# Types counted by ScalarE, the first bias add moved early, the third normalise split, and S(0) put ahead of T(1) and G(1)

## The edit

- The check for types: instead of 4 passes of GpSimd over `adj`, followed by 16 matmuls of TensorE that add up the upper halves of their output, ScalarE makes 4 activations (Relu) with an accumulator, and TensorE one small matmul.
- GpSimd's `add_bias(0)`, x(0) + bo, stands first instead of behind the coefficients of supertile 3.
- The scales of the GCN and output weights, and the statistics of supertiles 1 and 2, come earlier in VectorE's list; the output weight is split in three parts.
- h(1) is normalised by ScalarE (2 tiles) and VectorE (2 tiles) instead of by ScalarE (4 tiles).
- VectorE's part of the third normalise is cut into `shared_high_parts` and `shared_low_parts`, with `attention_high(1)` and a G(1) low part between them.
- S(0) stands before T(1) on TensorE, and the softmax of 0 before the evictions of T(1) and G(1) on the others.

```diff
@@ GpSimd
-            pool.wait_ge(h_ready, 2 * KT)
-            pool.wait_ge(adj_loaded, 16)
-            types_excess(0)
-            types_excess(1)
-            pool.wait_ge(weight_scales_ready, 1)
-            pool.wait_ge(adj_rest_loaded, 16)
-            types_excess(2)
-            types_excess(3)
+            pool.wait_ge(bo_loaded, 16)
+            add_bias(0)
             main_coefficients(1)
+            pool.wait_ge(h_ready, 2 * KT * 2)
             make_bias(0)
             make_bias(1)
             main_coefficients(2)
...
             main_coefficients(3)
             token_low(2)
-            add_bias(0)
@@ ScalarE
+            def types_above(n):
+                act.wait_ge(adj_loaded if n < 2 else adj_rest_loaded, 16)
+                piece = adj_all.rearrange("p t j -> p (t j)")[:, n * QUARTER:(n + 1) * QUARTER]
+                nc.scalar.activation(type_scratch[n], piece, ACT.Relu, bias=const_all[:, 2, 0:1], scale=0.5 / EDGE,
+                                     accum_out=type_sum[:, n:n + 1]).then_inc(type_sums, 1)
...
-            act.wait_ge(pair_bias_made, 1)
-            g_high_part(0, 0)
-            g_whole(0)
+            act.wait_ge(consts_made, 1)
+            for n in range(4):
+                types_above(n)
             for c in range(DC):
                 gcn_high_part(c)
...
             hg_high_part(0, 0)
-            act.wait_ge(wo_scale_ready, 1)
-            nc.scalar.activation(wo_hi[:, :, :], wo_raw[:, :, :], ACT.Copy,
-                                 scale=scale[:, SC_WO:SC_WO + 1]).then_inc(wo_high, 1)
-            for k in range(1, KT):
-                hg_high_part(0, k)
-            early_normalise(1, range(KT))
+            wo_high_part(0)
+            hg_high_part(0, 1)
+            early_normalise(1, range(0, EARLY_WIDE))
+            hg_high_part(0, 2)
+            wo_high_part(1)
+            wo_high_part(2)
+            hg_high_part(0, 3)
...
             def second_round():
+                move_scores(0)
                 for c in range(DC):
                     early_high_part(1, c)
-                move_scores(0)
+                exponentials(0)
                 g_high_part(1, 0)
                 g_whole(0)
-                exponentials(0)
@@ VectorE
+            statistics(2)
             for c in range(DC):
                 g_low_part(0, c)
             dve.wait_ge(pair_bias_made, 3)
             rows_and_low(0, 0)
...
+            early_normalise(1, range(EARLY_WIDE, KT))
+            rows_and_low(0, 2)
+            rows_and_low(0, DC)
...
             def second_round():
-                for c in range(DC):
-                    early_low_part(1, c)
+                wo_low_part(0)
+                wo_low_part(1)
                 dve.wait_ge(bias_made, 2)
                 masked_scores(0)
+                for c in range(DC):
+                    early_low_part(1, c)
+                wo_low_part(2)
+                third_mean_made()
+                attention(0, prev=False)
+                g_low_part(1, 0)
                 statistics(3)
-                g_low_part(1, 0)
-                attention(0, prev=False)
                 g_low_part(1, 1)
-                third_mean_made()
+                shared_high_parts(2)
                 attention_high(1, prev2=False)
                 g_low_part(1, 2)
-                shared_normalise(2)
+                shared_low_parts(2)
                 aggregated(1)
@@ TensorE
-            pe.wait_ge(consts_made, 1)
-            pe.wait_ge(pairs_copied, 2)
-            for n in range(4):
-                pe.wait_ge(type_excess, n + 1)
-                for piece in range(0, QUARTER, 512):
-                    tops = excess[n][:, piece:piece + 512].bitcast(f16).rearrange("p (n two) -> p n two", two=2)[:, :, 1]
-                    last = nc.tensor.matmul(bank[7][0:1, :], ones16[:, :], tops, start=(n == 0 and piece == 0),
-                                            stop=(n == 3 and piece == QUARTER - 512))
-            last.then_inc(type_row, 1)
...
-            early_transposes(1)
             pe.wait_ge(g_split, DC)
             scores_of(0, 0)
+            early_transposes(1)
```

More of the change, by code:

```diff
@@ L80, in gnn_layer_program @@
         norm_top = sb("norm_top", [1, 2])
+        type_sum = sb("type_sum", [P, 4])
         type_top = sb("type_top", [1, 1])
@@ L83, in gnn_layer_program @@
         peak_bits = sb("peak_bits", [P, 3], i32)
-        ones16 = sb("ones16", [P, 1], f16)
         has_types = sb("has_types", [P, 1], i32)
@@ L159, in gnn_layer_program @@
         QUARTER = HALF * S // 2
-        excess = [x_all[:, NSUP - n, :, :].rearrange("p k d -> p (k d)")[:, 0:QUARTER] for n in (9, 8, 6, 5)]
+        type_scratch = [x_all[:, NSUP - n, :, :].rearrange("p k d -> p (k d)")[:, 0:QUARTER] for n in (9, 8, 6, 5)]
         ty_x, ty_h, ty_hT_flat, ty_misc = (x_all[:, NSUP - 8 + n, :, :].rearrange("p k d -> p (k d)")
@@ L211, in gnn_layer_program @@
             w_transposed w_copied pq_projected q_copied m_done norm_made
-            x1_loaded top_step h_shared bound_ready bound_wide norm_rows norms_top norms_wide type_excess type_row type_step wo_scale_ready scale_step weight_scales_ready
+            x1_loaded top_step h_shared bound_ready bound_wide norm_rows norms_top norms_wide type_sums type_row type_step wo_scale_ready scale_step weight_scales_ready
             m_scale_ready m_high m_split gw_high gw_split gw_vector wo_high wo_split
@@ L224, in gnn_layer_program @@
          ones_made, w_transposed, w_copied, pq_projected, q_copied, m_done, norm_made,
-         x1_loaded, top_step, h_shared, bound_ready, bound_wide, norm_rows, norms_top, norms_wide, type_excess, type_row, type_step, wo_scale_ready, scale_step, weight_scales_ready,
+         x1_loaded, top_step, h_shared, bound_ready, bound_wide, norm_rows, norms_top, norms_wide, type_sums, type_row, type_step, wo_scale_ready, scale_step, weight_scales_ready,
          m_scale_ready, m_high, m_split, gw_high, gw_split, gw_vector, wo_high, wo_split,
@@ L381, in _ @@
             for n, value in enumerate(const_values.values()):
-                nc.gpsimd.memset(const_all[:, n, :], value)
-            ins = nc.gpsimd.memset(ones16[:, :], 1.0)
+                ins = nc.gpsimd.memset(const_all[:, n, :], value)
             ins.then_inc(consts_made, 1)
@@ L387, in _ @@
             nc.gpsimd.tensor_copy(ident16[:, :], ident[:, :]).then_inc(ident16_made, 1)
-            def types_excess(n):
-                piece = adj_all.rearrange("p t j -> p (t j)")[:, n * QUARTER:(n + 1) * QUARTER]
-                nc.gpsimd.tensor_scalar(excess[n], piece, -float(EDGE), 0.0, ALU.add, ALU.max).then_inc(type_excess, 1)
             def make_bias(n):
-                pool.wait_ge(type_excess, 2 * n + 2)
+                pool.wait_ge(type_sums, 2 * n + 2)
                 half = slice(n * HALF, (n + 1) * HALF)
@@ L399, in make_bias, with add_bias @@
                                         ALU.add, ALU.mult).then_inc(bias_made, 1)
-            pool.wait_ge(h_ready, 2 * KT)
-            pool.wait_ge(adj_loaded, 16)
-            types_excess(0)
-            types_excess(1)
-            pool.wait_ge(weight_scales_ready, 1)
-            pool.wait_ge(adj_rest_loaded, 16)
-            types_excess(2)
-            types_excess(3)
+            def add_bias(s):
+                pool.wait_ge(h_ready, 2 * KT * (s + 1))
+                nc.gpsimd.tensor_tensor(x_all[:, s, :, :], x_all[:, s, :, :],
+                                        bo_all[:, :, :].broadcast_to([P, KT, D]),
+                                        ALU.add).then_inc(x_biased, 1)
+            pool.wait_ge(bo_loaded, 16)
+            add_bias(0)
             main_coefficients(1)
+            pool.wait_ge(h_ready, 2 * KT * 2)
             make_bias(0)
@@ L419, in _ @@
                 pool.wait_ge(ty_free, NSUP + 1)
-            pool.wait_ge(bo_loaded, 16)
             def token_low(s):
@@ L429, in token_low @@
                                         ALU.subtract).then_inc(h_split, 1)
[L431 to L436, removed]
             def iteration(s, nxt=True, nxt2=True):
@@ L500, in gcn_high_part, with wo_high_part @@
                                      scale=scale[:, SC_GCN:SC_GCN + 1]).then_inc(gw_high, 1)
+            def types_above(n):
[3 more added lines that the diff above has]
+                                     accum_out=type_sum[:, n:n + 1]).then_inc(type_sums, 1)
+            def wo_high_part(c):
+                act.wait_ge(wo_scale_ready, 1)
+                nc.scalar.activation(wo_hi[:, c, :], wo_raw[:, c, :], ACT.Copy,
+                                     scale=scale[:, SC_WO:SC_WO + 1]).then_inc(wo_high, 1)
             def gcn_norm():
@@ L570, in _ @@
                                  scale=scale[:, SC_M:SC_M + 1]).then_inc(gw_high, 1)
-            for c in range(1, DC):
+            act.wait_ge(pair_bias_made, 1)
+            for c in range(DC):
                 g_high_part(0, c)
@@ L683, in statistics, with second_statistics @@
```

(90 more changed lines are left out.)

## The computation

```python
h = jnp.maximum(_layernorm(x, axis=-1), 0.0)
adj = dep_type_matrix != 0
dep_emb = dep_emb_table[dep_type_matrix]
hi_t = einsum('bid,de->bie', h, W1_w[:HID])[:, :, None, :] + einsum('bijd,de->bije', dep_emb, W1_w[HID:]) + W1_b
hj_t = einsum('bjd,de->bje', h, W2_w[:HID])[:, None, :, :] + einsum('bijd,de->bije', dep_emb, W2_w[HID:]) + W2_b
relevance = jnp.sum(hi_t * hj_t, axis=-1)
A = jax.nn.softmax(jnp.where(adj, relevance, NEG), axis=2)
h_syn = relu(einsum('bij,bjd->bid', A, h) @ gcn_w + gcn_b)
x = x + h_syn @ Wo_w + Wo_b
```

## The kernel as it stood

| | before |
|---|---|
| time, median of 3 runs | 383.42 us (381.75 to 383.49) |
| the profiled execution | 383.2 us, its span 381.3 us |
| TensorE matmul (PE) busy | 361.4 us, 95% of the span |
| VectorE (DVE) busy | 268.4 us, 70% |
| ScalarE (ACT) busy | 270.2 us, 71% |
| GpSimd (POOL) busy | 192.0 us, 50% |
| mean granted TensorE clock | 0.982 |

### Profiler output for the unedited kernel

One profiled execution on the slowest core, in us unless ns is written; L12 is line 12 of the kernel. 1 busy time (PEld: TensorE's weight loads), 2 busy tenths in 40 slices (PEclk: granted clock), 3 DMA queues, 4 the chain that ended last, 5 costly groups with the idle time before them and its releaser, 6 DMA issues.

```text
span 381.3 us, 9507 instructions
## 1 busy us (share of the span) xinstructions
PE 361.4 (95%) x3150; PEld 227.6 (60%) x3150; DVE 268.4 (70%) x663; ACT 270.2 (71%) x572; POOL 192.0 (50%) x353
## 2 busy tenths in 40 slices
PE   8998495799999999999999999999999999999986
PEld 8674263556566665656575756666565657575654
DVE  1779388758677777859595867777776949567674
ACT  3546368197887878787969788787878786974733
POOL 2089868028282836565473728283746556390000
PEclk9999889699999999999999999999999999999999
DMA  7961420556383947655565748393755644444143
GB/s 232 345 190 74 92 79 2 112 168 135 85 249 83 239 91 194 134 172 119 158 145 136 180 96 234 83 247 83 219 111 181 125 121 92 140 89 130 37 117 134
DMA packets 82216, 53.88 MB, mean 141 GB/s; under 512 B 45666, under 2 KB 82148, under 8 KB 82196
## 3 DMA queue, kind: packets, MB, share of 16 engines
q1 hardware_dynamic: 81488, 53.22, 53.7%
q0 software_dynamic: 64, 0.20, 0.3%
q10 hardware_dynamic: 644, 0.20, 0.2%
HBM read 17.44 MB, written 12.58 MB: 79 GB/s over the span
## 4 chain that ended last, share of the span: by engine, by line
PE 85%; POOL 5%; DVE 4%; ACT 2%; issue 2%; DVEq 0%; ACTq 0%; POOLq 0%
PE bank L1105 23%; PE bank L1106 22%; PE bank L1107 22%; PE bank L1199 6%; POOL x_all L392 3%; PE bank L1350 3%; PE bank L1345 3%; PE bank L1117 2%; DVE h_parts L1040 1%; PE bank L1149 1%; PE bank L1316 1%; POOL root_sq L346 1%; ACT h_tok L490 1%; PE bank L1140 1%; PE bank L1415 1%
## 5 line engine op out<-in xcount | busy, mean ns | idle before, releaser
L428 POOL TENSOR_TENSOR h_parts<-h_tok,h_parts 128x1536 f16<-128x1536 f32 (+1 forms) x14 | 42.0, 2999 | 98.1 <-ACT h_parts L481 98.1
L1105 PE MATMUL bank<-gw_hi,hT 128*128 128x385 f16 x192 | 63.6, 331 | 7.6 <-DVE hg_lo L771 6.4
L1107 PE MATMUL bank<-gw_hi,hT 128*128 128x385 f16 x192 | 63.3, 330 | 0.0
L1106 PE MATMUL bank<-gw_lo,hT 128*128 128x385 f16 x192 | 63.2, 329 | 0.0
L1105 PE MATMUL bank<-wo_hi,z_hi 128*128 128x384 f16 x180 | 58.8, 327 | 0.0
L1106 PE MATMUL bank<-wo_lo,z_hi 128*128 128x384 f16 x180 | 58.7, 326 | 0.0
L1107 PE MATMUL bank<-wo_hi,z_lo 128*128 128x384 f16 x180 | 58.7, 326 | 0.0
L434 POOL TENSOR_TENSOR x_all<-x_all,bo_all 128x1536 f32 (+1 forms) x16 | 55.2, 3453 | 0.0
L1105 PE MATMUL bank<-hT,m_hi 128*128 128x512 f16 x144 | 54.8, 381 | 0.0
L1106 PE MATMUL bank<-hT,m_hi 128*128 128x512 f16 x144 | 54.7, 380 | 0.0
L1107 PE MATMUL bank<-hT,m_lo 128*128 128x512 f16 x144 | 54.6, 379 | 0.0
(11 more groups left out here) (161 smaller groups left out, 695.7 us busy)
## 6 DMA issues: line engine op xcount, KB each, us to landing
x_all<-in_x_dram SPq DMA_DIRECT2D x16, 768.0 KB, 6.2
out_dram<-x_all SPq DMA_DIRECT2D x15, 768.0 KB, 4.0
hg_parts<-hg_lo SPq DMA_DIRECT2D x32, 192.0 KB, 3.3
hg_parts<-hg_hi SPq DMA_DIRECT2D x32, 192.0 KB, 3.6
x_all<-in_L_gnn_W_w_dram SPq DMA_DIRECT2D x2, 576.0 KB, 5.1
out_dram<-x_all SPq DMA_DIRECT2D x4, 192.0 KB, 1.9
gcn_raw<-in_L_gnn_gcn_w_dram SPq DMA_DIRECT2D x1, 576.0 KB, 10.7
x_all<-in_L_gnn_Wo_w_dram SPq DMA_DIRECT2D x1, 576.0 KB, 11.3
```

Source lines behind the costliest of these rows:

```text
L428: nc.gpsimd.tensor_tensor(h_parts[:, tiles, 1, :], h_tok[:, tiles, :], h_parts[:, tiles, 0, :], ALU.subtract).then_inc(h_split, 1)
L1105: nc.tensor.matmul(dst, lh, rh, start=(c == 0), stop=False)
L1106: nc.tensor.matmul(dst, lh, rl, start=False, stop=False)
L1107: last = nc.tensor.matmul(dst, ll, rh, start=False, stop=(c == DC - 1))
```

## A guess before measuring

TensorE, without a gap worth naming from about 80 us, was taken to set the end. Gains of 7.2 + 5.5 + 1.4 = 14.1 us, less 0.7 for small new waits, gave 13.4 us: 370.0 us, range 366.0 to 376.0.

## Timing with the edit

Faster: a run takes 3.1% less time than it did.

| | before | after |
|---|---|---|
| time, median | 382.97 us (4 runs) | 370.87 us (370.26 to 371.25, 4 runs) |
| the profiled execution's span | 381.3 us | 368.8 us |
| mean granted TensorE clock | 0.982 | 0.995 |

The ratio is 0.9687, with a 95% interval of 0.9658 to 0.9716: 3.1% faster, about 12 us.

The account below looks back on a forecast made before the run.

Parts of the forecast that it names:

- The two waits: TensorE idle before 80 us: 5.62 us before T(1), for h(1); 6.44 us before supertile 1's last hg tile, for a low part.
- the second of my two terms: Wait before the last hg tile of supertile 1: about 5.5 of 6.44 us go, plus about 1.4 us of clock.
- The idle time: About 5.5 us of TensorE's 6.44 us wait before the last hg tile of supertile 1 would go.
- The clock term: The hg tile behind the second wait, run at the full clock, saves about 1.4 us more.
- The first term: G(1) starts near 43.4 us instead of 50.6, with GpSimd freed of the types passes: 7.2 us gained.
- the way to end slower: ScalarE's types delay GCN weights and G(0)'s evictions, softmax idles TensorE, VectorE and GpSimd still collide: near 386 us; slower 0.02.
- The third part: Softmax in front of T(1)'s evictions leaves TensorE idle and at the slow clock for longer; part of ending near 386 us.
- small waits: Small new waits in the round give perhaps 0.7 us of the gain back.

## Afterwards

### Why the prediction was right

I said that TensorE stood still twice ahead of 80 us and set the end from there on, and forecast 370.0 us, as the sum of an earlier first product and a wait that goes. Measured were 370.87 us, from 382.97. All of the gain lies ahead of O(1), the output product of the second supertile (supertile 1), which began at 61.7 us instead of 74.6. The two waits and their direction were right; that the number came so close is in part luck, as the errors of the two terms have opposite signs.

These rows of the kernel before bear the main cause (timeline; VectorE's two high parts one by one, then GpSimd's token_low, the low parts of two tiles of h(2)):

```profile
61.56 1.80 DVE L1040 TENSOR_SCALAR h_parts<-h_tok,third_mul 128x384 f16<-128x384 f32 x1
63.28 3.57 DVE L1040 TENSOR_SCALAR h_parts<-h_tok,third_mul 128x384 f16<-128x384 f32 x1
...
61.44 1.71 POOL L428 TENSOR_TENSOR h_parts<-h_tok,h_parts 128x768 f16<-128x768 f32 x1 [0.49 <-ACT h_parts L481]
```

Point by point:

- **The main cause of the outcome**, which I had as the second of my two terms: VectorE's part of the third normalise (the tokens of supertile 2) no longer runs into GpSimd. Before, its two high parts took 5.29 us, because they fell on GpSimd's token_low (61.44 to 63.15 us) and x(0)+bo (63.10 to 66.63 us); the low part of hg(1), supertile 1's product with the GCN weight, stood behind them in its list, and TensorE waited 6.44 us for it. With nothing changed but where the high and low parts stand in VectorE's list, the high parts took 0.74 us, TensorE's wait 0.5 us, and the kernel 374.4 us: 8.0 of the 12 us.
- **Its size** I had as 5.5 us of idle time and 1.4 us of clock, 6.9 us. Measured were 7.9 us between the first matmul of hg(1) and of O(1). The idle time was right (6.44 to 1.14 us, 5.3). The clock term was too small: S(1), the scores behind the last hg tile, had run at the lower level too, and went from 2.6 to 1.4 us.
- **Its cause** I had right in kind and wrong in its parts: "some 4.5 us" of the 5.29 to x(0)+bo, nothing to token_low, to be cured by moving that add and splitting off the low parts. The two durations of before, 1.80 and 3.57 us against 0.41 undisturbed, say 1.4 us for token_low and 3.2 us for the add. Where the high parts stand is a cure by itself; with the add moved alone they took 2.12 us, and the kernel 379.5 us.
- **The first term**, an earlier start of G(1) (supertile 1's first large product, behind its transposes T(1) and the scores S(0)), I had as 7.2 us, start at 43.4 us. It started at 43.99 us, 6.4 us earlier, but only 5.0 us of that reached hg(1): G(1) waited 3.26 us for VectorE, and the granted clock fell, so that its first nine matmuls took 3.6 us from start to start instead of 1.9. The clock behind the new wait is the size that I left out.
- **Its path** was right: h(1) (supertile 1's normalised tokens), then GpSimd's bias passes, VectorE's masks, the head of the softmax, then the low part of T(1). One piece was missing, and it makes up the late start: ahead of the masks VectorE stood still for 0.85 us, and then the first of two low parts of the output weight took 1.34 us beside a bias pass instead of 0.61, so that the masks began 0.86 us after the bias passes had ended. It is the collision of the main cause once more, in a new place. With the types check put back in the changed kernel (its passes on GpSimd, its answer behind hg(0)), h(1) was ready at 46 us only, G(1) began at 54.06 us and the time was 380.2 us, so 9.3 us hang on freeing GpSimd (the answer, late here too at 39.7 us, was not what T(1) waited for). That this alone is enough was not seen: with the types check alone moved, in the old order, the kernel took 383.1 us. In its trace a load of `adj` came 3.1 us late, hg(0) began 2.0 us later than before, h(1) was ready at 45.6 us, behind the hg evictions in ScalarE's list, and VectorE gave the answer of the check at 45.0 us, last in its list; T(1) waits for both, and began at 46.7. In the changed kernel h(1) was ready at 35.5 us and the answer came at 34.6. How the 5.0 us divide between the answer, the earlier scales, and the halved and earlier h(1) was not measured, nor what the late load cost.
- **The new order**: I forecast that it would hold G(1) back ("7.2 us gained, not the 9 that TensorE alone would allow"). It does. With T(1) put back ahead of S(0), G(1) began at 40.23 us and the kernel took 368.2 us, 2.7 us less than the change as made.
- Of the way to end slower, two parts did not come: ScalarE's types did not delay the GCN weights (hg(0), the first product with them, began at 30.07 us instead of 31.61), and the high and low parts of the third normalise kept clear of GpSimd's long operations. The third part did: the softmax ahead of T(1)'s evictions left TensorE idle for 3.26 us and slow behind it.

My two terms came to 14.1 us and measured 12.9: 2.2 us too much in the first (7.2 for 5.0), 1.0 too little in the second (6.9 for 7.9). I had taken 0.7 us off for small waits, and the span ended 12.5 us earlier, 0.4 less than O(1) began.

### What to carry to other kernels

When a vector instruction takes many times its usual duration, look at what GpSimd runs in the same microseconds before you look at its data; moving it a few instructions earlier in its own engine's list can be worth more than moving work between engines. Freeing an engine pays only where nothing else in the way is late: look for the next gate in each engine's list, for instance a branch on which all engines wait, and who writes its condition at which place of its list. And look behind every long wait of TensorE for a slow stretch, over all the stages that it covers, both when a wait goes and when a new one comes: behind 6.4 us there was one here, behind 3.26 us too, and behind another of 3.27 us none.

### What the runs showed of the hardware

- **VectorE and GpSimd held each other up for most of an instruction, but not in every pair.** A `tensor_scalar` from SBUF to SBUF of 128x384 takes 0.41 us, and took 1.80 and 3.57 us beside two `tensor_tensor` of GpSimd, ending each time about 0.2 us after GpSimd's. A `scalar_tensor_tensor` with two SBUF inputs suffers too: 5.68 us for two instead of 1.14, and, with the types check alone moved, the split of the output weight 2.95 us instead of 1.42 beside GpSimd's bias passes. Low parts that read one operand from PSUM kept their time beside x(0)+bo (1.28 us for two from 22.27 us in the changed kernel, 1.28 before). The Trainium skill, SBUF — State Buffer, section Who interferes with whom, says that the two engines share a pair of ports, which an instruction holds to its end, and that a VectorE instruction contends when it runs in a two-port mode, or has two SBUF inputs while the GpSimd one reads SBUF. The durations agree in these cases; the mode shows in no row. In one they don't: the low parts of the GCN weight, with two SBUF inputs, took 1.66 us for three in the midst of one of GpSimd's types passes in the kernel before, and 1.68 us in the changed one, where GpSimd had only its small coefficient steps. Where a types pass had begun just ahead of the second of the three (x(0)+bo alone moved, and the types check put back in the changed kernel), that one took 1.40 us instead of 0.61 and the pass 3.90 instead of 3.62; the third, still beside it, took 0.61. The types passes take 3.6 us for 1024 elements, the bias passes 1.9 us for 2048; why the slow ones hold VectorE up only near their start stays open.
- **Unexplained gaps behind a skipped block.** Some way behind the `typed` branch TensorE stood still for 1.45 us, after 41 of the 48 matmuls of S(0), where no instruction waits for a semaphore, and VectorE for 0.85 us ahead of its first split of the output weight. In the same stretch (34 to 41 us) the queues that load instructions moved 4 packets, and none in 28 to 34 us. The kernel before has no such gap in S(0); there the block was passed in the 5.6 us in which TensorE had nothing to do. The Trainium skill, Runtime: NRT & Kernel Launch, section Instruction fetch mechanics, says that a taken branch to a place outside the window loaded ahead forces a fetch before execution goes on; the gaps would fit that, but no run here took the branch away, so the cause is not shown.
- **A load may land late.** The second half of `adj` made ScalarE wait until 27.56 us in one kernel's trace and 27.58 us in another's, while in a third the same pass ran from 24.16 us. Its issue, with the same list of loads ahead of it, took 9.9 us on the queue in those two and 8.5 in the third. Over all eight kernels' traces it took 8.4 to 10.2 us. What slowed it was not found.
